# Linear attention with queries times keys first, and the third down block in front of the transposed scores

**Trace summary.** One profiled execution on the slowest core, in us unless ns is written; L12 is line 12 of the kernel. 1 busy time (PEld: TensorE's weight loads), 2 busy tenths in 40 slices (PEclk: granted clock), 3 DMA queues, 4 the chain that ended last, 5 costly groups with the idle time before them and its releaser, 6 DMA issues.

```text
span 928.6 us, 21799 instructions
## 1 busy us (share of the span) xinstructions
PE 893.5 (96%) x7646; PEld 817.6 (88%) x7646; DVE 673.9 (73%) x1546; ACT 578.1 (62%) x1259; POOL 557.6 (60%) x911
## 2 busy tenths in 40 slices
PE   5789999999999999999999999999999999999995
PEld 3558999999999999999999999999999999998885
DVE  5566777777777777777777777777777777777755
ACT  3446667666666766666676666667666666666542
POOL 5223366656666675666667566656765656676556
PEclk9699999999999999999999999999999999999998
DMA  6433344433344443334444433444442244443000
GB/s 184 80 52 58 60 80 80 65 64 61 65 69 81 80 64 69 61 62 68 80 81 69 67 61 59 68 80 82 74 66 61 54 69 80 80 76 53 14 13 34
DMA packets 56249, 63.30 MB, mean 68 GB/s; under 512 B 8006, under 2 KB 43595, under 8 KB 56140
## 3 DMA queue, kind: packets, MB, share of 16 engines
q1 hardware_dynamic: 56140, 61.91, 38.3%
HBM read 15.48 MB, written 8.39 MB: 26 GB/s over the span
## 4 chain that ended last, share of the span: by engine, by line
PE 89%; DVE 4%; ACT 2%; issue 2%; POOL 1%; DMA 1%; SPq 1%; POOLq 0%; DVEq 0%; ACTq 0%
PE X L541 19%; PE X L445 18%; PE X L328 17%; PE S L557 7%; PE X L571 6%; PE S L461 6%; PE S L328 5%; PE X L369 5%; PE S L407 3%; PE S L369 2%; PE X L385 1%; DVE neg_max L953 1%; POOL k_stack L1195 1%; PE S L494 1%; DMA q_stack<-q_lo 1%
## 5 line engine op out<-in xcount | busy, mean ns | idle before, releaser
L1247 POOL TENSOR_TENSOR a_lo<-act_f,a_hi 128x512 fp32r<-128x512 f32 x128 | 163.8, 1293 | 176.3 <-ACT a_hi L701 176.3
L830 ACT ACTIVATE probs_all<-S 120x512 f32<-120x512 f32 x256 | 135.2, 602 | 29.8 <-PE S L557 29.8
L445 PE MATMUL X<-hT_lo,w_hi 128*128 128x256 f32 x512 | 148.2, 289 | 0.0
L707 ACT ACTIVATE late<-X 128x512 f32<-128x512 f32 x128 | 75.8, 592 | 112.7 <-PE X L445 112.7
L541 PE MATMUL X<-w_lo,a_hi 128*128 128x256 f32 x512 | 145.2, 284 | 0.0
L445 PE MATMUL X<-hT_hi,w_lo 128*128 128x256 f32 x512 | 143.0, 279 | 0.0
L445 PE MATMUL X<-hT_hi,w_hi 128*128 128x256 f32 x512 | 142.9, 279 | 0.0
L541 PE MATMUL X<-w_hi,a_hi 128*128 128x256 f32 x512 | 142.4, 278 | 0.0
L541 PE MATMUL X<-w_hi,a_lo 128*128 128x256 f32 x512 | 142.4, 278 | 0.0
L953 DVE TENSOR_REDUCE neg_max<-S 128x8 f32<-128x960 f32 x128 | 141.1, 1145 | 0.3 <-PE S L461 0.3
L961 DVE SCALAR_TENSOR_TENSOR act_f<-late,X 128x512 f32<-128x512 f32 x128 | 87.1, 681 | 36.2 <-ACT late L707 36.0
(11 more groups left out here) (174 smaller groups left out, 2414.1 us busy)
## 6 DMA issues: line engine op xcount, KB each, us to landing
q_stack<-q_hi SPq DMA_DIRECT2D x64, 256.0 KB, 5.1
xs<-in_x_dram SPq DMA_DIRECT2D x32, 256.0 KB, 2.7
q_stack<-q_lo SPq DMA_DIRECT2D x32, 256.0 KB, 7.0
out_dram<-x_tiles SPq DMA_DIRECT2D x31, 256.0 KB, 2.1
k_stack<-k_hi SPq DMA_DIRECT2D x128, 60.0 KB, 4.2
cs<-in_ctx_dram SPq DMA_DIRECT2D x32, 120.0 KB, 2.2
k_stack<-k_lo SPq DMA_DIRECT2D x64, 60.0 KB, 4.0
act_f<-in_L_xattn_W_dram SPq DMA_DIRECT2D x1, 1024.0 KB, 8.3
```

Source lines behind the costliest of these rows:

```text
L445: last = nc.tensor.matmul(o, (w1_hi, w1_lo)[s][:, c, m * P:(m + 1) * P], (hT_hi, hT_lo)[v][:, c], start=(n == 0), stop=(n == len(parts) - 1))
L707: nc.scalar.activation(th[:, u % 2], X[:, 2 + u % 2], ACT.Tanh, scale=0.5).then_inc(th_set, 1)
L830: nc.scalar.activation(probs[:, 2 * p:2 * p + 2], S[0:LK, p % 4].rearrange("k (h q) -> k h q", h=2), ACT.Exp).then_inc(probs_set, 1)
L1247: G.tensor_tensor(a_lo[:, u], act_f[:, u], a_hi[:, u].bitcast(F32), ALU.subtract).then_inc(a_split, 1)
```

**Timings so far.**

| what | before |
|---|---|
| time, median of 3 runs | 932.34 us |
| the profiled execution: its time, its span | 930.4 us, 928.6 us |
| mean granted clock of TensorE | 0.984 |
| PE busy | 893.5 us, 96% |
| PE weight loads busy | 817.6 us, 88% |
| DVE (VectorE) busy | 673.9 us, 73% |
| ACT (ScalarE) busy | 578.1 us, 62% |
| POOL (GpSimd) busy | 557.6 us, 60% |
| share of PE in the chain that ended last | 89% |
| mean share of 16 DMA engines | 38.3% for the main queue |

**Computes.**

```python
# layer 0
x = Q + (softmax(q @ k.T / 4) @ v) @ Wo + bo          # q from layernorm(Q), k and v from the context
x = x + silu(layernorm(x) @ W1 + b1) @ W2 + b2
# layer 1: query = x, key = value = context
Q_phi, K_phi = elu(query), elu(key)
KV   = einsum('bnd,bne->bde', K_phi, value)
Z    = 1 / (einsum('bnd,bd->bn', Q_phi, K_phi.sum(axis=1)) + 1e-6)
x    = query + einsum('bnd,bde->bne', Q_phi, KV) * Z[..., None]
out  = layernorm(x) * gamma + beta
```

**Patch.** The linear attention becomes (Q_phi K_phi^T) times context: K_phi is kept transposed (made from the transposed context that already lies in bank X0), `mixing` forms the 120x256 product of keys and queries in bank X1, ScalarE and VectorE copy and split it, and `linear_attention` multiplies it by the context's rows. `linear_state` and the copies of its result are gone. `mixing` stands ahead of the first up block and `linear_attention` behind it; half of the first scores goes behind the second half of the second up block; `down(2)` goes ahead of the transposed scores, which then stand four and four around `down(3)`. K_phi is made when the batch is f, its two parts and those of the context when it is d. The context buffers become four instead of two.

```diff
+            def mixing(e):
+                pe.wait_ge(qpT_split, done(e) + (QT - 1 if is_last(e) else 0))
+                pe.wait_ge(kp_split, done(e))
+                split_mm(X[0:LK, 1, 0:LQ], lambda c, s: (kp_hi, kp_lo)[s][:, c],
+                         lambda c, m: (qpT_hi, qpT_lo)[m][:, c], KD).then_inc(mix_ps, 1)
+            def linear_attention(e, b):
+                pe.wait_ge(mix_split, done(e))
+                pe.wait_ge(c_split, done(e))
...
-                    split_mm(S[:, 2 + t, 0:KVW], lambda c, s: (qpT_hi, qpT_lo)[s][:, c, t * P:(t + 1) * P],
-                             lambda c, m: (kv_hi, kv_lo)[m][:, e.slot, c], KD).then_inc(la_ps, 1)
+                for t in range(QT):
+                    split_mm(S[:, 2 + t, 0:KVW], lambda _, s: (mix_hi, mix_lo)[s][:, t * P:(t + 1) * P],
+                             lambda _, m: (c_hi, c_lo)[m][:, odd(e)], 1).then_inc(la_ps, 1)
...
-            def linear_state(b, d, f):
...
-                for c in range(KD):
-                    split_mm(X[:, 2 + c, 0:KVW], lambda _, s: (kp_hi, kp_lo)[s][:, c * P:(c + 1) * P],
-                             lambda _, m: (c_hi, c_lo)[m][:, b.slot], 1).then_inc(kv_ps, 1)
...
# period of TensorE
                 if e is not None:
+                    mixing(e)
+                up(0)
+                if e is not None:
                     linear_attention(e, b)
-                up(0)
                 if b is not None:
                     attention_columns(b, f, d, e)
...
                     scores(a, b, e, 0, 0)
+                up(1, [1])
+                if a is not None:
                     scores(a, b, e, 0, 1)
-                up(1, [1])
...
                 down(1)
-                if b is not None:
-                    linear_state(b, d, f)
+                down(2)
                 if a is not None:
                     for p in range(4):
                         scores_T(a, b, p)
-                down(2)
-                if a is not None:
-                    scores_T(a, b, 4)
-                    scores_T(a, b, 5)
                 down(3)
                 if a is not None:
-                    scores_T(a, b, 6)
-                    scores_T(a, b, 7)
+                    for p in range(4, PAIRS):
+                        scores_T(a, b, p)
                     for G in range(H // 4):
-                        attend(a, b, f, G)
+                        attend(a, d, f, G)
...
# ScalarE: K_phi from the transposed context, before the copies of keys and values; the copy of the mix
+                    act.wait_ge(cT_split, done(f))
+                    wait(act, kp_split, number(f) - 3)
+                    nc.scalar.activation(k_phi[:, f.slot], X[:, 0, 0:KD * LK].rearrange("p (k q) -> p k q", k=KD),
+                                         ACT.Relu, scale=-1.0).then_inc(c_mined, 1)
...
+                    nc.scalar.copy(mix_hi[:], X[0:LK, 1, 0:LQ]).then_inc(mix_hid, 1)
...
-                    for c in range(KD):
-                        act.wait_ge(kv_ps, done(b, KD, c + 1))
-                        nc.scalar.copy(kv_hi[:, b.slot, c], X[:, 2 + c, 0:KVW]).then_inc(kv_hid, 1)
...
# VectorE
+                    dve.wait_ge(mix_hid, done(e))
+                    lo_part(mix_lo[:], X[0:LK, 1, 0:LQ], mix_hi[:]).then_inc(mix_split, 1)
...
                     residual_out(e)
...
-                    for c in range(KD):
-                        lo_part(kv_lo[:, b.slot, c], X[:, 2 + c, 0:KVW], kv_hi[:, b.slot, c]).then_inc(kv_split, 1)
```

More of the change, by code:

```diff
@@ L11, with odd, turn @@
 AX = mybir.AxisListType
-Batch = namedtuple("Batch", "half slot")
+Batch = namedtuple("Batch", "four slot")
 def number(b):
-    return 2 * b.half + b.slot
+    return 4 * b.four + b.slot
+def odd(b):
+    return b.slot % 2
+def turn(b):
+    return 2 * b.four + b.slot // 2 + 1
 def done(b, per=1, k=None):
@@ L50, in build @@
     SCALE = float(DH) ** -0.5
-    assert QT == 2 and KD == 2 and B % 2 == 0 and B >= 10 and QT * D == BANK and SCALE == 0.25
+    assert QT == 2 and KD == 2 and B % 4 == 0 and B >= 16 and QT * D == BANK and SCALE == 0.25
     es = ExitStack()
@@ L80, in build @@
         xs = sb("xs", [P, 2, QT, D])
-        cs = sb("cs", [LK, 2, D])
+        cs = sb("cs", [LK, 4, D])
         x_bo = sb("x_bo", [P, QT, D])
@@ L107, in build @@
         cnT_hi, cnT_lo = sb("cnT_hi", [P, KD, LQ], F32R), sb("cnT_lo", [P, KD, LQ], F32R)
-        k_phi = sb("k_phi", [LK, D])
+        k_phi = sb("k_phi", [P, 4, KD, LK])
         c_hi, c_lo = sb("c_hi", [LK, 2, KVW], F32R), sb("c_lo", [LK, 2, KVW], F32R)
-        kp_hi, kp_lo = sb("kp_hi", [LK, D], F32R), sb("kp_lo", [LK, D], F32R)
-        kv_hi, kv_lo = sb("kv_hi", [P, 2, KD, KVW], F32R), sb("kv_lo", [P, 2, KD, KVW], F32R)
+        kp_hi, kp_lo = sb("kp_hi", [P, KD, LK], F32R), sb("kp_lo", [P, KD, LK], F32R)
+        mix_hi, mix_lo = sb("mix_hi", [LK, LQ], F32R), sb("mix_lo", [LK, LQ], F32R)
         x1, hn = sb("x1", [P, QT, D]), sb("hn", [P, QT, D])
@@ L152, in build @@
         x_loaded = [sem(f"x_loaded{i}") for i in range(2)]
-        c_loaded = [sem(f"c_loaded{i}") for i in range(2)]
+        c_loaded = [sem(f"c_loaded{i}") for i in range(4)]
         q_stacked, k_stacked, max_stacked, stored = (sem(n) for n in ("q_stacked", "k_stacked", "max_stacked", "stored"))
-        xT_ps, cT_ps, q_ps, k_ps, kv_rows_ps, kv_ps, s_ps, maxT_ps, st_ps, pv_ps, aug_ps = (
-            sem(n) for n in ("xT_ps", "cT_ps", "q_ps", "k_ps", "kv_rows_ps", "kv_ps", "s_ps", "maxT_ps", "st_ps", "pv_ps",
+        xT_ps, cT_ps, q_ps, k_ps, kv_rows_ps, mix_ps, s_ps, maxT_ps, st_ps, pv_ps, aug_ps = (
+            sem(n) for n in ("xT_ps", "cT_ps", "q_ps", "k_ps", "kv_rows_ps", "mix_ps", "s_ps", "maxT_ps", "st_ps", "pv_ps",
                              "aug_ps"))
@@ L160, in build @@
             sem(n) for n in ("cnT_ps", "wo_ps", "hT_ps", "f1_ps", "f2_ps", "qpT_ps", "la_ps"))
-        xT_hid, cT_hid, q_hid, k_hid, k_copied, v_copied, c_exped, kv_hid, probs_set, aug_set = (
-            sem(n) for n in ("xT_hid", "cT_hid", "q_hid", "k_hid", "k_copied", "v_copied", "c_exped", "kv_hid", "probs_set",
+        xT_hid, cT_hid, q_hid, k_hid, k_copied, v_copied, c_exped, mix_hid, probs_set, aug_set = (
+            sem(n) for n in ("xT_hid", "cT_hid", "q_hid", "k_hid", "k_copied", "v_copied", "c_exped", "mix_hid", "probs_set",
                              "aug_set"))
@@ L166, in build @@
             sem(n) for n in ("maxT_hid", "cnT_hid", "hT_hid", "th_set", "a_hid", "x2_exped", "qpT_hid"))
[L168 removed]
+        stat1, mv1, xn_set, xT_split, cT_split, q_split, k_split, k_phi_set, kp_hid, kp_split, mix_split = (
             sem(n) for n in ("stat1", "mv1", "xn_set", "xT_split", "cT_split", "q_split", "k_split", "k_phi_set", "kp_hid",
[L170 removed]
+                             "kp_split", "mix_split"))
         max_set, maxT_split, den_set, cn_set, cnT_split = (
@@ L192, in line @@
             def line(n):
-                return [Batch(m // 2, m % 2) if 0 <= m < B else None for m in (n + 1, n, n - 1, n - 2, n - 3, n - 4)]
+                return [Batch(m // 4, m % 4) if 0 <= m < B else None for m in (n + 1, n, n - 1, n - 2, n - 3, n - 4)]
             for n in range(-1, B + 4):
@@ L210, in is_first @@
         def is_first(b):
-            return isinstance(b.half, int) and b == Batch(0, 0)
+            return isinstance(b.four, int) and b == Batch(0, 0)
         def is_last(b):
-            return b is not None and isinstance(b.half, int) and number(b) == B - 1
+            return b is not None and isinstance(b.four, int) and number(b) == B - 1
         def k_bank(f):
@@ L225, in load_x @@
                     wait(sp, sem_, number(b) - 1)
-                sp.dma_start(xs[:, b.slot], x[bass.ds(number(b), 1)].rearrange("b (t p) d -> p (b t) d", p=P)
-                             ).then_inc(x_loaded[b.slot], 16)
+                sp.dma_start(xs[:, odd(b)], x[bass.ds(number(b), 1)].rearrange("b (t p) d -> p (b t) d", p=P)
+                             ).then_inc(x_loaded[odd(b)], 16)
             def load_c(b):
-                for sem_ in (cT_ps, k_phi_set, c_split):
-                    wait(sp, sem_, number(b) - 1)
+                for sem_ in (cT_ps, c_split):
+                    wait(sp, sem_, number(b) - 3)
                 sp.dma_start(cs[:, b.slot], ctx[bass.ds(number(b), 1)].rearrange("b k d -> k (b d)")
@@ L278, in copy_queries @@
                     for part, src in enumerate((q_hi, q_hi, q_lo)):
-                        sp.dma_start(q_stack[32 * part:32 * part + 32, f.slot].bitcast(F32), src[:].bitcast(F32)
+                        sp.dma_start(q_stack[32 * part:32 * part + 32, odd(f)].bitcast(F32), src[:].bitcast(F32)
                                      ).then_inc(q_stacked, 16)
@@ L294, in copy_keys @@
                                          ).then_inc(k_stacked, 16)
-                new = g is not None and not (isinstance(g.half, int) and g.half == 0)
```

(108 more changed lines are left out.)

23 lines of the change are left out of this document (5 added, 18 removed).

**Forecast.** TensorE was taken to bound the kernel; 932.3 - 23 (matmuls) + 13 (GpSimd) + 3 (second tile's scores) + 1 (end) = 926 us, with waits partly upper bounds, so 923 us was predicted, range 912 to 933.

**Effect.** Run time went up by 2.4%.

The changed kernel takes 955.36 us (median of 4 runs, 954.35 to 956.14) against 932.11 us for the kernel before (median of 4 as well); the ratio is 1.0238, with a 95% interval of 1.0221 to 1.0256. It is slower by 23 us.

What follows compares the result with a forecast made beforehand.

Steps and rivals of the forecast that it cites:

- What bounds the kernel: Whole kernel: TensorE, busy 96% of the span and 89% of the last-ending chain, so the start-to-start step of matmuls counts.
- The saving of 0.72 us a batch: TensorE's linear attention and mixing: six fewer matmuls a batch at 0.12 us each, 23 us over 32 batches.
- The wait for GpSimd: Ahead of `down(2)`, now right behind `down(1)`: a wait for the third low part, 0.4 us, 13 us over the run.
- I count these as even: ScalarE's eight exponentials and copies: fewer matmuls to hide under, but longer scores behind `down(3)` shorten Q_phi's wait; net zero.
- The scores of the second tile: Later `residual_out` delays the first tile's maxima about 0.3 us; these scores may wait 0.1 us, 3 us in all.
- The end: At the end of the run: the extra copy and split of the mix is serial, about 1 us.
- The way to the other side: ScalarE's exponentials and copies end last: 0.6 us beside GpSimd's 0.4 us a period, 942 us; slower by over 0.5%: 0.10.

**Why the prediction missed: saved matmuls had covered a wait, and the new order put ScalarE on the path.**

The main cause of the 23 us: the third down block now stands ahead of the transposed scores, which start 22.12 us into the period in place of 20.35 us, so that ScalarE's eight exponentials and what follows them end last; and nothing is left between the second down block and the third to cover GpSimd's part. The order alone, on the old linear attention, took 949.17 us against 932.02 us; the new linear attention with the old order took 936.48 us; the changed kernel without the wait for GpSimd took 940.42 us.

- **What bounds the kernel**, TensorE, was read rightly for the kernel before, but only for that order. The 96% came with waits that were nearly closed: the weight load of the first transposed scores stood 0.34 us behind the end of VectorE's low part of the hidden rows, where it stands 0.12 us behind it when it has to wait, and the Q_phi transposes waited 0.19 us. After the change PE's share of the chain fell from 89% to 68%.
- **The saving of 0.72 us a batch** was the right count and the right step: the profile has 192 matmuls fewer and the block of 0.72 us is gone. The error lies in letting it count in full at this place. With the order put back alone, the period was 26.98 us for 26.97 us before: 0.41 us were lost to a wait ahead of the first transposed scores, for VectorE's low part of the hidden rows, and the rest went into the 0.11 us wait of the second tile's scores and a slightly longer step. With six other matmuls in the freed place, and the third high part written earlier so that these need not wait, the period fell to 26.64 us and the time to 925.66 us against 934.32 us; with the earlier high part alone it was 27.12 us.
- **The wait for GpSimd, forecast at 0.4 us a period and 13 us in all,** is there, and its mechanism and size were right: the weight load sits idle 0.48 us. Writing the third high part ahead of the fourth tanh took the wait away, shortened the two down blocks by 0.45 us and brought the changed kernel from 955.36 to 940.42 us, 15 us. Against the kernel before, the two blocks are 0.62 us longer; the 0.17 us that stay without the wait, the longer step among them, were not in the sum.
- **"I count these as even"**, said of the exponentials and the copies behind them, is the step that failed. It weighed the longer stretch of scores behind the last down block and left out that all of them start later. Measured, the stretch from the context transposes to those of Q_phi and the attended values take 0.30 and 0.22 us longer, 0.52 us a period or 14 us in the 27 middle periods; in the kernel with the order alone the same two blocks grew by 0.28 and 0.22 us. The trace of before had what was needed. From the start of the first transposed scores to the next Q_phi transposes the work is a chain: 0.5 us to the first exponential, eight exponentials of 0.55 us, the exponential of Q_phi with 0.63 us, and VectorE's last step on Q_phi with 0.69 us, 6.2 us in all. In the kernel before there were 7.0 us for it (6.62 us to the end of the period and 0.39 us of the next), so 0.8 us to spare, and the change took 1.38 us of down block out of these: 0.6 us too many. The order alone cost 0.57 us a period. From the first transposed scores to the next Q_phi transposes it then takes 6.17 us with the order alone, 6.19 us in the changed kernel and 6.16 us in that with the earlier high part: the length of the chain each time.
  Rows of that chain from the kernel before:

```profile
525.59 2.07 ACT L830 ACTIVATE probs_all<-S 120x512 f32<-120x512 f32 x4
...
530.69 0.63 ACT L727 ACTIVATE late<-late 128x512 f32<-128x512 f32 x1
...
531.35 0.69 DVE L1001 SCALAR_TENSOR_TENSOR late<-late 128x512 f32<-128x512 f32 x1 [0.72 <-ACT late L727]
532.10 0.66 PE L369 MATMUL X<-ident,late 128*128 128x128 f32 x4
```

- **The scores of the second tile, forecast at 0.1 us a period,** took 0.11 us longer: their second half waits for the maxima of the first tile, as the forecast said.
- **The end, forecast at 1 us,** cost 5.9 us, of which 4.05 us came with the new linear attention alone. The mix is formed from all of Q_phi, so the last batch cannot go on tile by tile: from its last Q_phi transposes to the last matmul's start it takes 5.15 us for 2.8 us before. In the period before that it takes 5.7 us from Q_phi's transposes to the linear attention, for 2.1 us before, with an up block moved in between but no younger batch to fill the rest.
- **The way to the other side** was named rightly (ScalarE's chain 0.6 us beside GpSimd's 0.4 us), but as a case of one in ten. Its 942 us come from 0.28 us a period net, where 0.65 us were measured: the down blocks took 0.22 us more than that, the second tile's scores 0.11 us and the longer step 0.12 us, while ScalarE's part took 0.08 us less. The end came on top.

The sum as it should have stood, per middle period: -0.72 + 0.62 + 0.52 + 0.11 + 0.12 (step) = +0.65 us, 17.6 us over 27, near the 17.0 us found; with 5.9 us at the end, 0.75 us at the start and 0.4 us behind the last matmul that is the measured 24 us of span. No run parts the 0.12 us of the step from the rest.

**What to carry to other kernels.**

Matmuls on a TensorE that is busy 96% of the time may still be the cover of somebody else's wait: before counting removed ones at their full step, ask what the next block waits for and when that lands. For a block that moves, draw the chain that hangs on the blocks it passes (here scores, exponentials, Q_phi, its transposes) and compare its length with the room that is left in the period; here it had 0.8 us to spare, and the block was 1.38 us long. And where a saving vanishes, try a block of the same length from elsewhere in the freed place. Where an instruction waits for several semaphores, look for the end of each before one of them is blamed: the weight loads' view named a transfer here that had landed 0.20 us before VectorE's part was done.

**What the runs showed of the hardware that was not expected.**

At the end of the run, where the last batch is alone, its matmuls ran at half the clock, and more of them than before. The stretch of the last batch's matmuls, before (columns: stretch, its length, PE busy and count, granted clock, DMA share, GB/s):

```profile
919.30:921.70 2.40, 2.34 (x12) 0.59 0.31 108
```

and after, the mix, its round trip and the linear attention:

```profile
941.40:945.60 4.20, 3.26 (x12) 0.50 0.18 62
```

A granted clock of 0.50 is the lower level, 1.2 GHz, and the step from matmul to matmul is 0.215 us there, against 0.118 to 0.120 us for the same matmuls at 1.00. Ahead of this stretch TensorE had sat idle 2.94 us for Q_phi and 0.92 us for its low part; in the kernel before it had sat idle 2.40 us for Q_phi, and the step of its last batch went from 0.126 us to 0.215 us within the first four matmuls. The rows of after:

```profile
939.19 0.44 PE L409 MATMUL X<-ident,late 128*128 128x128 f32 x2 [2.94 <-DVE late L1020]
...
941.42 0.57 PE L338 MATMUL X<-qpT_lo,kp_hi 128*120 128x256 f32 x1 [0.92 <-DVE qpT_lo L945]
...
945.00 0.42 PE L338 MATMUL S<-c_hi,mix_lo 120*128 120x258 f32 x1
...
945.21 0.42 PE L338 MATMUL S<-c_hi,mix_hi 120*128 120x258 f32 x1
```

The slightly longer step in the middle periods, 0.118 for 0.115 us in the down blocks behind the transposed scores, stands in the changed kernel and in the runs with the new linear attention, and with the order alone in the last of the two blocks (1.42 us for 1.38 us), at a granted clock of 1.00 over 400 to 600 us. What makes it was not tried and stays open.
